# The edge product of a message-passing layer over 128 rows instead of 64

**Trace summary.** One profiled execution on the slowest core, in us unless ns is written; L12 is line 12 of the kernel. 1 busy time (PEld: TensorE's weight loads), 2 busy tenths in 40 slices (PEclk: granted clock), 3 DMA queues, 4 the chain that ended last, 5 costly groups with the idle time before them and its releaser, 6 DMA issues.

```text
span 1698.3 us, 41805 instructions
## 1 busy us (share of the span) xinstructions
PE 1580.5 (93%) x11011; PEld 1223.6 (72%) x11012; DVE 960.0 (57%) x2841; ACT 627.2 (37%) x1718; POOL 330.3 (19%) x926
## 2 busy tenths in 40 slices
PE   2899999999979999899997999999999999996996
PEld 1555565555657777678886888888878888874885
DVE  5788888878842122232335666666636777774111
ACT  6677787877731111111112222222224444440000
POOL 1565675656620000000000000000012111120000
PEclk8999999999999999999999999999999999997998
DMA  4266575757596766433354655666432221211444
GB/s 133 70 171 180 145 207 146 199 147 205 146 270 198 204 193 193 136 114 118 133 161 124 168 160 160 169 174 177 120 111 71 80 80 62 79 60 69 146 153 153
DMA packets 353541, 245.57 MB, mean 145 GB/s; under 512 B 195242, under 2 KB 337382, under 8 KB 353510
## 3 DMA queue, kind: packets, MB, share of 16 engines
q1 hardware_dynamic: 353510, 245.19, 50.4%
HBM read 138.17 MB, written 99.31 MB: 140 GB/s over the span
## 4 chain that ended last, share of the span: by engine, by line
issue 60%; PE 32%; DVE 3%; POOL 2%; DVEq 1%; SPq 0%; DMA 0%; POOLq 0%
PE ps L1386 21%; PE ps L1475 8%; POOL work L651 2%; PE ps L1429 1%; PE ps L1427 1%; DVE e_buf L1005 1%; DVE work L951 0%; PE ps L1421 0%; DMA arena<-turned_blocks 0%; SPq L419 0%; PE ps L1362 0%; DVE small L1262 0%; PE ps L1374 0%; DVE e_buf L1021 0%; PE ps L1379 0%
## 5 line engine op out<-in xcount | busy, mean ns | idle before, releaser
L1475 PE MATMUL ps<-arena 128*128 128x256 f16 (+1 forms) x5000 | 610.5, 274 | 21.8 <-DMA arena<-cnt_blocks 8.2
L1475 PEld LDWEIGHTS ps<-arena 128*128 128x128 f16 x5000 | 488.4, 98 | 122.9 <-issue 53.5
L1386 PE MATMUL ps<-e_buf 128*128 128x400 bf16 (+1 forms) x2476 | 376.6, 308 | 23.6 <-DVE e_buf L1005 23.5
L1386 PEld LDWEIGHTS ps<-e_buf 128*128 128x128 bf16 x2476 | 219.1, 98 | 169.9 <-DVE e_buf L1005 53.9
L1469 PE MATMUL ps<-arena 128*128 128x256 f32 x1250 | 278.5, 379 | 1.3 <-DMA arena<-wgt_blocks 1.3
L1469 PEld LDWEIGHTS ps<-arena 128*128 128x128 f32 x1250 | 235.4, 190 | 32.4 <-issue 1.5
L636 POOL TENSOR_SCALAR e_buf<-e_buf,w_col 128x128 bf16<-128x128 bf16 x600 | 225.0, 390 | 159.4 <-DVE e_buf L1001 152.1
L651 POOL TENSOR_TENSOR work<-work 128x256 f32<-128x256 f32 x75 | 54.5, 727 | 995.9 <-ACT work L844 995.9
L1005 DVE TENSOR_SCALAR e_buf<-iota,off_g,front 128x400 bf16<-128x400 f16 (+1 forms) x619 | 220.2, 402 | 32.9 <-issue 21.3
L1001 DVE TENSOR_SCALAR e_buf<-iota,front 128x128 bf16<-128x128 f16 x419 | 114.7, 279 | 44.4 <-PE ps L1386 30.0
L677 ACT ACTIVATE e_buf<-e_buf,front 128x128 bf16<-128x128 bf16 x219 | 88.3, 403 | 106.7 <-DVE e_buf L1001 104.9
(11 more groups left out here) (214 smaller groups left out, 1571.4 us busy)
## 6 DMA issues: line engine op xcount, KB each, us to landing
arena<-turned_blocks SPq DMA_DIRECT2D x75, 800.0 KB, 4.3
wgt_blocks<-arena SPq DMA_DIRECT2D x25, 1600.0 KB, 10.3
arena<-wgt_blocks SPq DMA_DIRECT2D x25, 1600.0 KB, 8.3
cnt_blocks<-work SPq DMA_DIRECT2D x25, 800.0 KB, 5.5
turned_blocks<-arena SPq DMA_DIRECT2D x25, 800.0 KB, 3.6
e_raw<-edge_features_padded SPq DMA_DIRECT2D x25, 576.0 KB, 7.8
edge_features_padded<-in_edge_attr SPq DMA_DIRECT2D x24, 512.0 KB, 9.9
out<-arena SPq DMA_DIRECT2D x24, 128.0 KB
```

What stands on the lines that cost most here:

```text
L1386: return pe.matmul(bank[:, 0:wide], rows_, cols, start=start, stop=True, skip_group_check=True)
L1475: m = pe.matmul(agg[par][:, 0:wide], BLK16[par][:, b * P:(b + 1) * P], ZH[zin(i)][:, b * ZW + part * D:b * ZW + part * D + wide], start=(b ...
```

**Starting point.**

| what | before |
|---|---|
| time, median of 3 runs | 1699.55 us (1698.46 to 1700.66) |
| profiled execution, own time | 1700.06 us |
| profiled execution, span | 1698.3 us |
| TensorE matmuls busy over the span | 1580.5 us (93%) |
| TensorE weight loads busy over the span | 1223.6 us (72%) |
| VectorE, ScalarE, GpSimd busy over the span | 960.0, 627.2, 330.3 us |
| edge product, instructions | 50 matmuls (two to a product), median 428 ns |
| ScalarE copy ahead of it | 25, each 362 ns |

**Reference program.**

```python
h = relu(layernorm(x))
msg_in = concatenate([h[src], edge_attr], axis=-1)      # 256 + 64 features
messages = msg_in @ W_message                           # (320, 256)
agg = segment_sum(messages, dst, num_segments=n)
h2 = layer_norm(relu(agg) + h, scale, bias)
nodes_out = three_layer_mlp_with_skips(h2)
x = x + layer_norm(h + nodes_out, scale, bias)
```

**Modification.** The transposed edge sums and the edge weights take all 128 partitions instead of 64. The upper 64 rows are zero on both sides: the sums' tile was already zero in its upper 64 columns before the transpose, and the weights' region is filled with zeros by GpSimd at the start. The weight load waits for the fill, and so does TensorE ahead of the message stage.

```diff
-        eaT = sb("eaT", [DE, P], F32)
+        eaT = sb("eaT", [P, P], F32)
+        s_wpad = sem("edge_weight_padding_set")
# SyncE, loading the late weights
+                    sp.wait_ge(s_wpad, 1)
                     sp.dma_start(late["W_edge"][0:DE, :], w["L2_gnn_W_message"][D:D + DE, :]).then_inc(s_wlate, 16)
# GpSimd, at the start
+            pool.memset(late["W_edge"], 0.0).then_inc(s_wpad, 1)
# ScalarE
             def edge_copy(n):
                 wait(act, s_eat, n + 1)
-                act.activation(eaT[:, :], edge_t[0:DE, :], ACT.Copy, scale=msg_scale[0:DE, :]).then_inc(s_eac, 1)
+                act.activation(eaT[:, :], edge_t, ACT.Copy, scale=msg_scale).then_inc(s_eac, 1)
# TensorE
+            pe.wait_ge(s_wpad, 1)
             def edges_add(n, par):
                 wait(pe, s_eac, n + 1)
-                pe.matmul(agg[par][:, 0:D], eaT[:, :], late["W_edge"][0:DE, :], start=False, stop=False,
+                pe.matmul(agg[par][:, 0:D], eaT[:, :], late["W_edge"], start=False, stop=False,
                           skip_group_check=True)
```

**Estimate beforehand.** The prediction took TensorE to bound the message stage and summed 1699.55 - 8.7 (gap gone) + 0.5 (given back) = 1691.3 us, with a range of 1688.5 to 1697 us.

**Effect.** The edit hardly moved the run time (-0.48%).

| what | before | after |
|---|---|---|
| time, median of 6 runs each | 1698.99 us (1697.55 to 1700.66) | 1690.37 us (1688.89 to 1693.77) |
| ratio after to before, 95% interval | | 0.9952 (0.9939 to 0.9964) |
| span of the profiled execution | 1698.3 us | 1688.3 us |
| first to last edge transpose (24 tile periods) | 1242.6 to 1499.4, 256.8 us | 1240.2 to 1489.3, 249.1 us |

The kernel became 8.6 us faster by the medians. The profiled spans differ by 10.0 us. Of these, 2.4 us lie ahead of the message stage. Both kernels do the same work there but for one early fill, and the four kernels of the experiments, which have the fill too, reach the first transpose at 1242.0 to 1243.9 us; so this part is taken as variation from run to run. The stage itself, between the first and the last transpose of edge sums, became 7.7 us shorter.

The account below looks back on a forecast made before the run.

Parts of the forecast that it names:

- the matmuls in flight: Edge product in each message-stage tile: where rows go from 128 to 64 and back, the weight load waits for these.
- TensorE sets the pace of the message stage: Message stage, about 1243 to 1503 us: TensorE is busy 258.79 of 260 us at granted clock 1.00.
- 0.35 us of each tile was no streaming: Six aggregation matmuls, edge product and two transposes take 1.65 us per tile; 128-row work of that size would take 1.30.
- f32 weights after f16 ones: Rival at the edge product: these cause the gap, not the rows; time stays at 1699.5 us; no change given 0.11.
- the rows made alike: Edge product: the change leaves the columns and makes the rows alike, so the 0.35 us gap per tile should go.
- The term 25 x 0.35 = 8.7 us: Message stage: gain expected from removing the gap in each of the 25 row tiles, 8.7 us in all.
- the added work costs nothing: ScalarE copy keeps its length per partition, off the path; fill is one early 128x256 GpSimd instruction; waits met long before.
- The 0.5 us given back to a wait for GpSimd's sums at the second MLP layer: TensorE comes a third of a microsecond earlier to each second MLP layer, which waits for GpSimd's sums: 0.5 us lost.
- The idle 5.1 us of weight loads: Entry to the edge product: the weight load idles on issue 24 times, 5.1 us in all, read as loads in the open.
- The rival of a falling clock: Message stage: 128-row product costs 5% of granted clock, 260 us grows by 13, time 1704 us; slower given 0.03.

**Why the prediction was right.**

The main cause of the 8.6 us (1698.99 to 1690.37 us) is that the edge product no longer makes TensorE change between 64 rows and 128 rows in each node tile. In such a visit to 64 rows the weight loads did not run ahead of their matmuls, neither on the way in nor on the way out, and the visit cost 0.34 us of an 11.40 us tile period. With nothing but the product put back to 64 rows, and the zero fill, the added waits and the wider ScalarE copy kept, the kernel took 1700.16 us beside 1701.71 for the kernel before on the same chip (ratio 0.9992, 0.9983 to 1.0002), and the time of the message stage went back to 256.8 us over 24 tiles, where 128 rows had taken 249.1. What inside TensorE holds the load back, the matmuls in flight as the prediction read it or something else, no run shows.

- **That TensorE sets the pace of the message stage** held. After the change its matmuls are busy 250.15 of 251 us, and the 0.34 us saved in the stretch around the product is what the tile period lost (11.40 to 11.06 us).
- **That 0.35 us of each tile was no streaming**, found by comparing starts with 128-row work of the same size, held: the stretch of six aggregation matmuls, product and two transposes fell from 1.65 to 1.31 us, where 1.30 was expected. It is made of 0.09 us at the way in (0.75 in place of 0.66), 0.20 at the way out (0.63 in place of 0.43) and 0.05 at the transposes behind it.
- **That the cause was the change of row count, and not f32 weights after f16 ones**, held, and was a reading only until the runs. Two products over 64 rows side by side, the edge term counted twice, cost 10.8 us more than one, 25 x 0.43, which is their streaming. The same two set apart, with 128-row work between them, cost 20.1 us more than one; in a steady tile they added 0.82 us in place of 0.43. But "the rows made alike" was too narrow: a product over 96 rows, unlike its neighbours, gained as much as one over 128 (ratio 0.9955 beside 0.9952). The rows need not be equal: 96 were enough.
- **The term 25 x 0.35 = 8.7 us** was slightly too large. From the first to the last transpose of edge sums the stage became 7.7 us shorter in 24 tile periods. The 20 steady ones give 20 x 0.34 = 6.8, and the first four only 0.9 together (0.09, 0.29, 0.26 and 0.25). In the first the product waits for ScalarE's copy, and before the fifth no transposes follow the product, so the way out is shorter. With the last tile's 0.34 the stage gained about 8.0 us.
- **That the added work costs nothing** held. The ScalarE copy takes 368 ns in place of 362, and TensorE waits for it once, for 0.5 us, before and after.
- **The 0.5 us given back to a wait for GpSimd's sums at the second MLP layer** did not happen. TensorE waits for these sums twice inside the stage, for 0.8 us in both kernels, and both times at the third MLP layer of an early tile. That this error did not show in the total is luck: the term above was too large by about the same amount. The total could not have shown it anyway, as the interval of the ratio leaves room for a gain of 6.1 to 10.4 us. The slack was in the trace of the kernel before: in a steady tile GpSimd's sum ended at 1297.70 and the MLP layer that needed it began at 1298.38, 0.68 us later, and only a third of a microsecond was taken from it.
- **The idle 5.1 us of weight loads** was used as a sign of the gap, and rightly not as its price. The loads idle 0.21 us at the way in, and the matmuls lose 0.09. Ahead of the 512-column product that prepares the last layer, which runs over 128 rows, the loads idle on issue 50 times for 12.1 us before and 12.5 after, and its matmuls still follow each other at streaming pace (1.71 us for four). The price is read from start to start of matmuls.
- **The rival of a falling clock** did not come about: the granted clock of the stage was 1.00 before and after.

**What to carry to other kernels.**

Where TensorE is full, compare the starts of a product over few rows with those of full-row work of the same columns. If the weight load begins at the same moment as its matmul, and not ahead of it, the visit to the smaller row count may be what costs: here 0.34 us for each visit to 64 rows, and nothing for 96. Zeros in the missing rows took it away, and they were cheap because they were written once, outside the loop. If the rows can't be filled, putting the small products side by side is the next thing to try: two in a row paid for one visit, two apart for two. The whole gain was 0.5% of this kernel, as it has only 25 such visits.

**What the runs showed of the hardware.**

Amid 128-row work, a product over 96 rows behaves as one over 128 does (1.31 us for the stretch of six aggregation matmuls, product and two transposes, with either), and one over 64 rows does not (1.65 us). Where between 64 and 96 rows the change lies was not tried. The way out of 64 rows is dearer than the way in: 0.20 us where aggregation matmuls follow, 0.25 where transposes do and 0.31 where the 512-column product does, against 0.09. The kernel has another such place, in the trace of the kernel before: in the build stage a bias product over a single row (L1427) stands ahead of full-row ones (L1429). The timeline of the matmuls and of the loads there:

```profile
481.68 0.69 PE L1427 MATMUL ps<-b_early,ones_row 1*128 1x256 f32 x2
482.31 1.13 PE L1429 MATMUL ps<-W_early,arena 128*128 128x256 f32 x4
481.68 0.29 PEld L1427 LDWEIGHTS ps<-b_early,ones_row 1*128 1x128 f32 x2 [0.33 <-ACT arena L697]
482.31 0.73 PEld L1429 LDWEIGHTS ps<-W_early,arena 128*128 128x128 f32 x4 [0.33 <-issue]
```

The load at the way out idles the same 0.33 us, and from the bias product to the next matmul it takes 0.63 us, as behind the product over 64 rows. For line L1429 the idle load time is 8.3 us over the 25 tiles. Whether filling those rows would shorten that stage was not tried. TensorE waits for other engines there (23.5 us for VectorE ahead of the one-hot products of L1386 alone), so the idle time is no measure of it.
